# A three-layer perceiver block on one core: new load order and fold order at the start, and a values product on row halves with one more round of lag in the self-attention

**Profile.** One profiled execution on the slowest core, in us unless ns is written; L12 is line 12 of the kernel. 1 busy time (PEld: TensorE's weight loads), 2 busy tenths in 40 slices (PEclk: granted clock), 3 DMA queues, 4 the chain that ended last, 5 costly groups with the idle time before them and its releaser, 6 DMA issues.

```text
span 1132.4 us, 26523 instructions
## 1 busy us (share of the span) xinstructions
PE 1076.8 (95%) x9129; PEld 876.0 (77%) x9129; DVE 846.6 (75%) x2160; ACT 575.9 (51%) x1621; POOL 635.2 (56%) x986
## 2 busy tenths in 40 slices
PE   6989899999999999999977899999999999899998
PEld 4766677777777777777656688888888888799998
DVE  5666587777778877777764888888888888666674
ACT  2334355455555554554553576766676767622221
POOL 0227676776768676776874755555545556422221
PEclk8899999999999999999999999999999999999999
DMA  9312211112121112111321100000000000000000
GB/s 329 135 48 63 60 43 48 57 46 59 46 59 50 53 46 60 46 55 50 134 73 69 82 1 1 2 1 2 1 2 1 1 2 1 1 11 15 14 19 20
DMA packets 28513, 51.17 MB, mean 45 GB/s; under 512 B 3432, under 2 KB 17384, under 8 KB 26728
## 3 DMA queue, kind: packets, MB, share of 16 engines
q1 hardware_dynamic: 28392, 49.61, 13.9%
HBM read 46.45 MB, written 3.15 MB: 44 GB/s over the span
## 4 chain that ended last, share of the span: by engine, by line
PE 74%; DVE 9%; ACT 8%; issue 4%; POOL 4%; DMA 1%; DVEq 0%; ACTq 0%; SPq 0%; POOLq 0%
PE ps L970 14%; PE ps L972 11%; PE ps L971 11%; PE ps L1002 6%; PE ps L1067 6%; PE ps L1036 5%; PE ps L1047 5%; PE ps L1090 4%; PE ps L1201 3%; PE ps L1212 2%; ACT words L905 2%; ACT words L893 2%; DVE words L1563 2%; ACT words L889 1%; PE ps L1188 1%
## 5 line engine op out<-in xcount | busy, mean ns | idle before, releaser
L970 PE MATMUL ps<-rounded 128*128 128x256 f32 (+1 forms) x1376 | 415.2, 302 | 7.8 <-DVE words L1442 4.9
L972 PE MATMUL ps<-rounded 128*128 128x256 f32 (+1 forms) x1376 | 392.2, 285 | 0.0
L971 PE MATMUL ps<-rounded 128*128 128x256 f32 (+1 forms) x1376 | 391.8, 285 | 0.0
L970 PEld LDWEIGHTS ps<-rounded 128*128 128x128 f32 x1376 | 260.3, 189 | 76.9 <-issue 64.7
L972 PEld LDWEIGHTS ps<-rounded 128*128 128x128 f32 x1376 | 261.4, 190 | 1.4
L971 PEld LDWEIGHTS ps<-rounded 128*128 128x128 f32 x1376 | 261.5, 190 | 1.4
L621 POOL TENSOR_TENSOR words<-words 128x256 f32<-128x256 f32 (+1 forms) x128 | 128.7, 1005 | 174.6 <-DVE words L1442 174.6
L795 ACT ACTIVATE words<-ps,words 128x257 f32<-128x257 f32 x256 | 119.4, 472 | 155.1 <-DVE words L1420 113.4
L801 ACT COPY words<-ps 128x512 f32<-128x512 f32 x128 | 75.0, 586 | 73.6 <-PE ps L1047 73.6
L905 ACT COPY words<-ps 32x256 f32<-32x256 f32 x256 | 93.0, 363 | 28.9 <-PE ps L1188 26.7
L1420 DVE TENSOR_REDUCE words<-ps 128x2 f32<-128x514 f32 x128 | 87.6, 684 | 22.7 <-PE ps L1002 20.9
(11 more groups left out here) (127 smaller groups left out, 1990.5 us busy)
## 6 DMA issues: line engine op xcount, KB each, us to landing
words<-in_kvT SPq DMA_DIRECT2D x64, 257.0 KB, 2.6
words<-in_pairs SPq DMA_DIRECT2D x8, 1024.0 KB, 6.8
words<-in_kvn SPq DMA_DIRECT2D x64, 128.0 KB, 2.3
words<-in_x SPq DMA_DIRECT2D x2, 1024.0 KB, 9.7
words<-in_qS SPq DMA_DIRECT2D x1, 2048.0 KB, 8.2
words<-in_gu SPq DMA_DIRECT2D x2, 1024.0 KB, 8.9
words<-in_oS SPq DMA_DIRECT2D x1, 2048.0 KB, 8.2
out<-words SPq DMA_DIRECT2D x8, 256.0 KB, 2.1
```

What stands on the lines that cost most here:

```text
L970: nc.tensor.matmul(o, wh, xh, start=first and j == 0, stop=False)
L971: nc.tensor.matmul(o, wh, xl, start=False, stop=False)
L972: ins = nc.tensor.matmul(o, wl, xh, start=False, stop=last and j == n - 1)
```

**Old kernel.**

| | before |
|---|---|
| time, median of 3 runs | 1133.95 us |
| profiled execution: time / span of the trace | 1134.2 us / 1132.4 us |
| busy: TensorE matmul, VectorE, ScalarE, GpSimd | 95%, 75%, 51%, 56% of the span |
| TensorE busy, 0 to 20 us and 20 to 40 us | 10.72 us and 17.00 us |
| TensorE busy, 700 to 900 us (self-attention), each 40 us | 39.40 to 39.43 us |
| chain that ended last, by engine | TensorE 74%, VectorE 9%, ScalarE 8%, issue 4%, GpSimd 4%, DMA 1% |
| from one weights transpose of an even step to the next, from 702.22 us | 10.76, 11.77 and 11.58 us |

**Task.**

```python
def reference(x, ctx_512, ...):                     # x: (64, 32, 256), ctx_512: (64, 257, 64)
    x = x + xattn(layernorm(x), ctx_512, Wq, w_kc_q, w_kc_kv, W_qr, W_kr, Wo)
    x = x + attn(layernorm(x), q_w, kr_w, down_w, upk_w, upv_w, o_w)
    x = x + ffn(layernorm(x), w_gate, w_up, w_down)
    return x

def attn(h, ...):                                   # self-attention, the scores' part
    ...
    v = (c_kv @ upv_w.T).reshape(b, s, NKV, HD).transpose(0, 2, 1, 3)
    ...
    scores = where(causal, einsum('bhqd,bhkd->bhqk', q, kf) / sqrt(HD), min)
    out = einsum('bhqk,bhkd->bhqd', softmax(scores), v)
    return out.transpose(0, 2, 1, 3).reshape(b, s, NH * HD) @ o_w.T
```

**Change tried.** In the self-attention, the values product is cut into two halves of 64 rows (two sequences each): eight multiplications of 64 rows by 128 columns in place of four of 128 rows by 256 columns, with the block-diagonal operand half as wide and one PSUM bank for each half. The transposed weights move to the second half of the scores' bank, and their copies wait for the mask of the step. The transpose, the values product and the projection each come one step later; the softmax tiles are four in place of two, the projected values two in place of one.

At the start, only two input tiles are loaded ahead of the second and third set of weights, the others in two later loads; two tables come later. The folds of three sets are made before the first query unit, and the rows and units are each moved one set back. The statistics are taken over two, six, three, three and two tiles in place of eight and eight. The diff, cut to its core:

```diff
 
 
 SG = 8
-LAG = 5
+LAG = 6
 SC_PAIRS = 16
 SU = 4
 
...
-        sm = carve(2, 2 * P)
+        sm = carve(4, 2 * P)
         smax = carve(2, 8)
         ssum = carve(2, 8)
         srcp = carve(2, 8)
...
         hid = carve(2, FT)
-        bd = carve(2, 4, BT * 64)
+        bd = carve(2, 4, 2 * 64)
+        v = [v, carve(2, 512)]
         gs = place(top[0] - 2048, 4, 2 * D)
 
...
-        AVS = ps[:, 5, :]
+        TRS = ps[:, 2, 2 * P:4 * P]
+        AVS = ps[:, 4:6, 0:2 * P]
+        AVP = AVS.rearrange("p h (k t) -> p h k t", k=4)
+
+        def halves(c):
+            return c.rearrange("p k (h t) -> p h k t", h=2)
         VPS = ps[:, 3, :]
         OPS = [ps[:, 7, 0:D], ps[:, 6, 0:D]]
...
             xt = a["x"].rearrange("b s d -> (b s) d").rearrange("(t p) d -> p t d", p=P)
             sp.dma_start(ring[:, 0], a["pairs"][0]).then_inc(ld_w[0], 16)
             sp.dma_start(ident, a["ident"]).then_inc(ld_x[0], 16)
-            sp.dma_start(xres[:, 0:NT // 2], xt[:, 0:NT // 2]).then_inc(ld_x[0], 16)
+            sp.dma_start(xres[:, 0:2], xt[:, 0:2]).then_inc(ld_x[0], 16)
             sp.dma_start(ring[:, 1], a["pairs"][1]).then_inc(ld_w[1], 16)
-            sp.dma_start(xres[:, NT // 2:], xt[:, NT // 2:]).then_inc(ld_x[1], 16)
+            sp.dma_start(ring[:, 2], a["pairs"][2]).then_inc(ld_w[2], 16)
             sp.dma_start(klraw[0:64], a["kvn"][:, 0, LC]).then_inc(ld_l, 16)
             sp.dma_start(klcos[0:64], a["ncos"][0:1, LC].to_broadcast([64, P])).then_inc(ld_l, 16)
-            sp.dma_start(XCOS, a["xcos"]).then_inc(ld_tab, 16)
-            sp.dma_start(XSIN, a["xsin"]).then_inc(ld_tab, 16)
-            sp.dma_start(KCOS, a["kcos"]).then_inc(ld_tab, 16)
-            sp.dma_start(NCOS, a["ncos"][:, 0:LC]).then_inc(ld_tab, 16)
-            for p in range(2, RING):
-                sp.dma_start(ring[:, p], a["pairs"][p]).then_inc(ld_w[p], 16)
+            sp.dma_start(XCOS, a["xcos"]).then_inc(ld_xt, 16)
+            sp.dma_start(XSIN, a["xsin"]).then_inc(ld_xt, 16)
+            sp.dma_start(xres[:, 2:8], xt[:, 2:8]).then_inc(ld_x[1], 16)
             for p in range(RING, XP):
 
                 sp.wait_ge(fold_done, 4 * (p - RING + 1))
                 sp.dma_start(ring[:, p % RING], a["pairs"][p]).then_inc(ld_w[p], 16)
+                if p == RING:
+                    sp.dma_start(xres[:, 8:], xt[:, 8:]).then_inc(ld_x[2], 16)
+                    sp.dma_start(KCOS, a["kcos"]).then_inc(ld_tab, 16)
+                    sp.dma_start(NCOS, a["ncos"][:, 0:LC]).then_inc(ld_tab, 16)
                 if p == RING:
                     sp.dma_start(rdown, a["down"]).then_inc(ld_v, 16)
...
                 act.wait_ge(fold_done, k + 1)
                 nc.scalar.copy(W2[:, p], fold_out(k, D)).then_inc(fold_evac, 1)
                 k += 1
-                if p:
-                    lnT_out(2 * p, 2 * p - 1, 7)
-                if p == 1:
+                if p > 1:
+                    lnT_out(2 * p - 2, 2 * p - 3, 7)
+                if p == 2:
                     act.wait_ge(klT_done, 1)
                     act.wait_ge(klT_zero, 1)
                     for e in range(2):
                         half = slice(64 * e, 64 * e + 64)
                         last = nc.scalar.copy(klT[half, half], LKT[half])
                     last.then_inc(klT_evac, 1)
-                if p in (1, 2):
-                    act.wait_ge(lnT_evac, 2 * p)
-                    split_x_hi(p - 1, p - 1)
-                if p > 1:
-                    pre_units(step, p - 2, p - 1)
+                if p in (2, 3):
+                    act.wait_ge(lnT_evac, 2 * p - 2)
+                    split_x_hi(p - 2, p - 2)
+                if p > 2:
+                    pre_units(step, p - 3, p - 2)
             act.wait_ge(ld_k, 32)
             for kc in range(KD):
 
@@ -864,12 +871,14 @@
                     last = nc.scalar.copy(w[:, :, :, g, 16:32], folded[:, :, g])
                 last.then_inc(fold_evac, 1)
                 k += 1
-                lnT_out(NT - 1 + kc, NT - 2 + kc, 7)
-            pre_units(step, XP - 2, XP)
+                lnT_out(NT - 3 + kc, NT - 4 + kc, 7)
+            pre_units(step, XP - 3, XP - 2)
             for kc in range(KD):
                 act.wait_ge(fold_done, k + 1)
                 nc.scalar.copy(WV[:, kc], fold_out(k, 512)).then_inc(fold_evac, 1)
                 k += 1
+                lnT_out(NT - 1 + kc, NT - 2 + kc, 7)
+            pre_units(step, XP - 2, XP)
             x_tiles(act, step)
 
...
-                    if alive(r, 3, cur, prev):
-
-                        if r == 3 and not prev:
+                    if alive(r, 4, cur, prev):
+
+                        if r == 4 and not prev:
                             act.wait_ge(bd_zero, 1)
-                        act.wait_ge(strans_done, n - 2)
-                        at_least(act, sav_done, n - 4)
+                        act.wait_ge(strans_done, n - 3)
+                        if alive(r, 2, cur, prev):
+                            act.wait_ge(smasked, n - 1)
+                        at_least(act, sav_done, n - 5)
                         for b in range(BT):
-                            dst = bd[32 * b:32 * b + 32, 1 - g].rearrange("p k (c b s) -> p k c b s", c=2, b=BT)[:, :, :, b]
+                            dst = bd[32 * b:32 * b + 32, 1 - g].rearrange("p k (c b s) -> p k c b s", c=2, b=2)[:, :, :, b % 2]
                             last = nc.scalar.copy(dst, TRS[32 * b:32 * b + 32].rearrange("p (k c s) -> p k c s", k=4, c=2))
                         last.then_inc(bd_act, 1)
...
                     act.wait_ge(sshifted, n - 1)
-                    nc.scalar.activation(sm[:, g], sm[:, g], ACT.Exp).then_inc(sexp_done, 1)
-                if alive(r, 4, cur, prev):
-
-                    act.wait_ge(sav_done, n - 3)
-                    at_least(act, sproj_done, n - 4)
-                    nc.scalar.copy(ctxH[:, g].rearrange("p k t -> p (k t)"), AVS).then_inc(sctx_evac, 1)
+                    nc.scalar.activation(sm[:, r % 4], sm[:, r % 4], ACT.Exp).then_inc(sexp_done, 1)
+                if alive(r, 5, cur, prev):
+
+                    act.wait_ge(sav_done, n - 4)
+                    at_least(act, sproj_done, n - 5)
+                    nc.scalar.copy(halves(ctxH[:, g]), AVP).then_inc(sctx_evac, 1)
                 if g:
                     spread_weights()
                 if r == (0 if prev else 1) and cur and not is_tile(u, NF - 1):
@@ -924,9 +935,9 @@
                 if r in (2, 4) and cur:
 
                     act.wait_ge(v_done, 2 * u + r // 2)
-                    if prev:
-                        act.wait_ge(sav_done, 8 * u - 2 + r // 2)
-                    nc.scalar.copy(v[:, r // 2 - 1], VPS).then_inc(v_evac, 1)
+                    if u > 1:
+                        act.wait_ge(sav_done, 8 * (u - 1))
+                    nc.scalar.copy(v[par][:, r // 2 - 1], VPS).then_inc(v_evac, 1)
 
                 if cur and not prev and r == 4:
...
-                        first_rows(2 * p - 2)
+                    if p > 1 and kc == 1:
+                        first_rows(2 * p - 4)
                 fold_bank(k)
                 for c in range(CH):
                     last = nc.tensor.matmul(fold_out(k, CH * P)[:, c * P:(c + 1) * P], qr[:, c * P:(c + 1) * P], kr,
...
+                if p > 1:
+                    first_rows(2 * p - 3)
+                if p == 2:
                     pe.wait_ge(kl_ready, 1)
                     nc.tensor.transpose(LKT, kl[0:64], ident[0:64, 0:64]).then_inc(klT_done, 1)
-                if p == 2:
+                if p == 3:
                     pe.wait_ge(klT_evac, 1)
-                if p > 1:
-                    pre_units(step, p - 2, p - 1)
+                if p > 2:
+                    pre_units(step, p - 3, p - 2)
             pe.wait_ge(ld_v, 32)
             pe.wait_ge(ld_k, 32)
...
-                    if up is rupk:
-                        first_rows(NT - 2 + kc)
+                    first_rows((NT - 4 if up is rupk else NT - 2) + kc)
                 if up is rupk:
-                    pre_units(step, XP - 2, XP)
+                    pre_units(step, XP - 3, XP - 2)
+            pre_units(step, XP - 2, XP)
 
             pe.wait_ge(fold_evac, NFOLD)
...
-                if alive(r, 3, cur, prev):
-
-                    pe.wait_ge(sweights_ready, n - 2)
-                    at_least(pe, bd_act, n - 3)
+                if alive(r, 4, cur, prev):
+
+                    pe.wait_ge(sweights_ready, n - 3)
+                    at_least(pe, bd_act, n - 4)
+                    at_least(pe, smasked, min(8 * NF, n - 2))
                     for e in range(2):
-                        last = nc.tensor.transpose(TRS[:, e * P:(e + 1) * P], sm[:, 1 - g, e * P:(e + 1) * P], ident)
+                        last = nc.tensor.transpose(TRS[:, e * P:(e + 1) * P], sm[:, (r + 2) % 4, e * P:(e + 1) * P], ident)
...
-                if alive(r, 4, cur, prev):
-
-                    wm, a = item(r, 4)
```

(158 more changed lines are left out.)

**Effect.** Slower: a run takes 1.0% more time than it did.

The changed kernel takes 1143.47 us (median of 7 runs, 1142.16 to 1149.33), against 1133.95 us before (7 runs): the ratio is 1.0103, with a 95% interval from 1.0076 to 1.0129. It is slower by about 1%, where 1124 us were forecast. Its seven runs lie in two groups, 1142.16 to 1143.47 us and 1147.87 to 1149.33 us; the trace is of a run of the first group.

What follows compares the result with a forecast made beforehand. It took TensorE as held at the start by what reaches it, and self-attention pairs without a values projection by a loop through mask, softmax, keys and copies. Gains 8 + 3 - 1 = 10 us: 1124 us, 8 in 10 between 1110 and 1134 us.

Steps and rivals of the forecast that it cites:

- The fourth fold begins at about 22 us: At the start: with two tiles' statistics in VectorE's way instead of eight, TensorE begins the fourth weight set's fold at about 22 us.
- net 8 us: At the start: 9 to 10 us gained, about 2 us given back by one more unit at its end; 8 us faster.
- The statistics of the normalization no longer stand in VectorE's way: At the start: three folds follow each other as loads land, with statistics of two tiles in VectorE's way instead of eight.
- The values product in two halves saves about 0.3 us a step: Self-attention: halves side by side give TensorE about 0.3 us a step, 20 us over 64 steps, most not reaching the end.
- The copies of the transposed weights, which must now wait for the mask: Self-attention: copies end at 705.20 us, the exponential slips by 0.3 us; two pairs of steps in four lose 0.3 us.
- Pairs with a values projection win 0.6 us each: Self-attention: two pairs in four win some 0.6 us; with the other two's losses, about 2 to 4 us over eight blocks.
- The transposes, products and projections, each one step later: End of the self-attention: the longer lag costs about 1 us.
- The strongest way to the other side: Self-attention: late copies lengthen all 32 pairs by 0.5 us, 16 us against 8 us from the start; 1142 us. Slower: 0.10.

**Why the prediction was wrong.**

The kernel was forecast to become 10 us faster, 8 us at the start and 2 us in the self-attention; it became 9.5 us slower. The main cause of the measured outcome is the start. There the change moved VectorE's normalizing of each pair of input row tiles into the very set of folds in which TensorE transposes them, behind the remainders of that set's folds, where it had been one set ahead. TensorE's waits for normalized rows grew from 4.9 us (2 waits) to 14.8 us (7 waits), and the first cross-attention scores came at 103.0 instead of 93.9 us, which is the whole 9 us by which the trace is longer (what else changed cancels out: 2.8 us less in the cross-attention, 0.6 us less and 3.2 us more in the self-attention and behind it). This is shown from both sides: with the rows put one set ahead again in the changed kernel, the first scores came at 93.5 us and the ratio to the kernel before fell from 1.0103 to 1.0045, about what the self-attention's change costs by itself (1.0044); with only that lead taken away from the kernel before, the waits were 16.6 us, the first scores came at 106.3 us, and the kernel took 1149.25 us against 1132.66 us. Where the start was left as it was, four traces have the first scores at 90.4 to 93.9 us; the three without the lead have them at 103.0 to 106.3 us.

Point by point:

- *The fourth fold begins at about 22 us instead of 34.35 us.* Right, even at 19.15 us. TensorE was kept by what reached it, and two tiles' statistics in place of eight let the first three folds run on. Of the 15.2 us, 5.7 us are the first query unit, which stood ahead of this fold before and is only put off; it was taken at 2.5 us, its time at the full clock, but had run at half of it.
- *So 9 to 10 us are gained, less one unit at the end, 2 us: net 8 us.* This is the step that failed. It took a head start for a gain and put TensorE's waits for normalized rows in the sets between at nothing, without a reason. The new index of the rows stood in the diff: TensorE's and VectorE's loops now name the same tiles in the same set. From the fourth set on TensorE waited 1.6 to 4.3 us in each, and 2.8 and 1.1 us in the two groups of folds behind the eighth. The lead of 15.2 us at the fourth fold was 9.1 us at the fifth and nothing at the eighth (66.22 against 66.23 us), and with one unit more still owed, the start ended 9.1 us late. Instead of -8 us it measured +9.1 us.
- *The statistics of the normalization no longer stand in VectorE's way.* Only for the first two tiles. Those of the next six stood between two folds and made the longest wait, 4.29 us; 3.4 us of it were left with the lead restored. There, too, portions of statistics held the units (10.2 us of waits for rope products instead of 5.7 us), and the start was no faster than before (93.5 against 93.9 us).
- *The values product in two halves saves about 0.3 us a step on TensorE, most of which doesn't reach the end.* Right: the distance from the values product to what follows it in the chain fell from 0.87 to 0.60 us. The 17 us (0.27 us in 64 steps) ended as TensorE's waiting: in the self-attention its waits grew from 16.2 to 32.9 us, 9.2 us of them in front of the values product itself, for VectorE to have read the one before. The Trainium skill, TensorEngine Tiling (Array Packing), section "Key Properties", says that different tiles can load weights and multiply in parallel; this trace agrees: sixteen multiplications of 64 by 64 weights and 128 columns take 0.60 us where eight of 128 by 64 and 256 columns took 0.87 us.
- *The copies of the transposed weights, which must now wait for the mask, delay the exponential by 0.3 us, and pairs of steps without a values projection lose it.* Right: by the starts of the transposes in the timeline they went from 10.76 to 11.14 us. The wait alone, put into the kernel before, took those pairs to 11.17 us and the kernel from 1132.2 to 1139.75 us (ratio 1.0073). With a PSUM bank of their own for the weights in these steps, the self-attention's change took 1129.85 us instead of 1136.68 us (ratios 0.9974 and 1.0044 to the kernel before), and the pair 10.72 us. Thus the loop through mask, softmax, key copies and weight copies holds these pairs, not TensorE. The wait is there because the weights moved into the scores' bank, which the mask reads. The Trainium skill, PSUM — Partial Sum Buffer, section "PSUM bank collisions raise a hardware error", says that two engines must not be on one bank and quadrant at once, not even both reading. No run here shows what happens without the wait.
- *Pairs with a values projection win 0.6 us each, and the self-attention 2 to 4 us over eight blocks.* Mis-sized, and with it the sign of the sum: by the same starts they went from 11.57 and 11.61 us to 11.43 us, 0.14 to 0.18 us less. Two pairs that lose 0.36 to 0.38 us and two that win so little make each block in the middle 0.42 us longer (44.71 to 45.13 us). (The forecast's own figures, twice 0.6 less twice 0.3 us a block, give 4.8 us over eight blocks.) The chain of waits runs there through the late copies, the exponential, the context copy and then ScalarE's copy of the projected values (0.59 us), for which the next queries on TensorE wait: TensorE's waits for that copy grew from 1.6 to 5.0 us. The chain was read, not tried.
- *The transposes, products and projections, each one step later, cost about 1 us at the end.* Mis-sized: it cost 3.1 us with the self-attention's change alone, 3.2 us in the whole change: the last transpose of weights comes 9.2 us behind the last scores (983.0 to 992.2 us), before 4.4 us (977.2 to 981.6 us). Part of it, as the program's order has it, is work that left the first block of the self-attention, which is 1.9 us shorter (48.20 to 46.30 us); that was not tried by itself. With the 0.6 us less from first to last scores the self-attention and its tail came to 2.6 us more, where 2 us less were forecast.
- *The strongest way to the other side: the late copies lengthen all 32 pairs by 0.5 us, and the kernel ends at 1142 us.* Its time was nearly met, by luck: only half of the pairs grew, by 0.36 to 0.38 us, and the start, which it had as a gain of 8 us, made the loss.

One thing was not forecast: the cross-attention took 2.8 us less. A wait of 4.3 us for the last keys, which the trace of before shows in front of one projection, is no longer among TensorE's waits after they were loaded earlier. Three traces with the new load have 502.7, 504.3 and 504.9 us for the stage, the five without it 505.5 to 507.1 us. The load was not tried by itself.

**What to carry to other kernels.**

When a pipeline is shifted, write down for every pair of loops which item the maker handles and which item the taker handles in the same turn: a lead of one turn that becomes none costs a wait in every turn, and a head start at the beginning hides it. A shorter operation on a busy engine is worth nothing in the steps that another engine's loop ends, and moving a tile into a bank that others use can lengthen that very loop. Judge a pipelined stage by the period of its middle: the distance from its first to its last instruction also changes when work only moves out of it.

**What the runs showed of the hardware.**

TensorE's granted clock fell to half, 1.2 GHz, behind an idle stretch although the engine had just been busy at 2.4 GHz: in the changed kernel it was busy for 15.2 of the 16.2 us from 5.00 to 21.16 us at a mean granted clock of 1.00, then idled 4.29 us, and the window from 25 to 30 us shows 0.66. Not every idle stretch did this: ahead of 80.82 us the engine idled 2.79 us, and the windows from 75 to 90 us show 1.00.

The same stretch of a program can be granted different clocks in different runs. In the kernel before, the four windows from 15 to 35 us show 0.79, 0.50, 0.50 and 0.51, and the first cross-attention scores come at 93.9 us; in the kernel that differs from it by one wait in the self-attention, they show 0.71, 0.95, 1.00 and 1.00, and the scores come at 90.4 us.

The time of a run goes with its mean granted clock. The changed kernel took 1142.16 to 1143.47 us at 0.990, and 1147.87 to 1149.33 us at 0.979 to 0.981, 4 to 7 us more. The kernel before, in its runs beside the experiments, took 1129.18 to 1130.03 us in ten runs at 0.990 and 0.991, and 1135.99 and 1136.03 us in two at 0.980. At like clocks the two kernels are thus 12 to 14 us apart, more than the 9.5 us between the medians. What sends a run to one clock or the other was not tried.
